# Attention plus two-expert layer: side matmuls in bursts of 3, 3 and 2, row sums every four tiles, values three tiles a step

**Profile.** The page is one execution under the profiler, slowest core; times in us unless marked ns, Lnnn a source line. Parts: engine busy times, 40 slices in busy tenths (PEclk is TensorE's granted clock), DMA queues, the critical chain, the costliest instruction groups (busy, mean ns, idle before and its releaser), DMA issues.

```text
span 2411.5 us, 63708 instructions; the slowest of 8 cores (2402.1 to 2411.5 us)
## 1 busy us (share of the span) xinstructions
PE 1964.1 (81%) x23571; PEld 854.2 (35%) x23728; DVE 913.3 (38%) x1788; ACT 2089.4 (87%) x2312; POOL 453.9 (19%) x515
## 2 busy tenths in 40 slices
PE   4758888998888988889777788878888778887747
PEld 2533334433334433344333333333343223433224
DVE  5833454343443244533222223332343333332344
ACT  4649898998989998899999999899989999999911
POOL 5844342023431143421100000000000000000000
PEclk9879999999999999999999999999999999999977
DMA  9551021021212101222641131111311223110110
GB/s 245 160 104 39 17 41 39 24 56 26 50 29 43 43 24 28 54 61 59 116 95 41 44 90 34 39 39 30 110 41 41 57 66 78 39 41 12 39 55 35
DMA packets 58996, 137.68 MB, mean 57 GB/s; under 512 B 12960, under 2 KB 33856, under 8 KB 52560
## 3 DMA queue, kind: packets, MB, share of 16 engines
q1 hardware_dynamic: 31136, 86.33, 14.5%
q0 software_dynamic: 27568, 47.27, 8.1%
HBM read 112.54 MB, written 33.59 MB: 61 GB/s over the span
## 4 chain that ended last, share of the span: by engine, by line
ACT 43%; PE 29%; issue 14%; DVE 8%; DMA 3%; POOL 1%; ACTq 0%; DVEq 0%; POOLq 0%; SPq 0%
ACT pt L1184 41%; PE psS L656 10%; PE psZ L689 4%; PE psP L598 3%; PE psX L672 3%; PE psP L737 2%; PE psP L590 2%; DMA wv_s<-wv 2%; DVE zr L906 2%; PE psP L725 1%; PE psP L702 1%; PE pn L737 1%; ACT zb L1163 1%; DMA wk_s<-wk 1%; DVE t L921 0%
## 5 line engine op out<-in xcount | busy, mean ns | idle before, releaser
L1184 ACT ACTIVATE pt<-psS 128x1024 bf16<-128x1024 f32 x2048 | 1955.2, 1028 | 146.4 <-PE psS L656 93.0
L656 PE MATMUL psS<-Qb,Kb 64*64 64x512 bf16 x8192 | 840.4, 397 | 276.0 <-ACT pt L1184 259.4
L672 PE MATMUL psX<-pt,Vb 64*64 64x512 bf16 x4096 | 690.8, 382 | 13.0 <-ACT pt L1184 8.6
L672 PE MATMUL psY<-pt,Vb 64*64 64x512 bf16 x4096 | 678.6, 383 | 0.0
L656 PEld LDWEIGHTS psS<-Qb,Kb 64*64 64x64 bf16 x8192 | 271.7, 104 | 932.9 <-issue 900.8
L672 PEld LDWEIGHTS psX<-pt,Vb 64*64 64x64 bf16 x4096 | 247.7, 106 | 105.1 <-issue 34.8
L689 PE MATMUL psZ<-pt,ones_s 128*32 128x512 bf16 x4096 | 274.8, 389 | 0.5 <-ACT pt L1184 0.5
L672 PEld LDWEIGHTS psY<-pt,Vb 64*64 64x64 bf16 x4096 | 224.4, 106 | 0.0
L1269 POOL DMA_DIRECT2D attn_s<-anbuf x32 | 17.9, 560 | 760.3 <-DVE anbuf L943 690.9
L895 DVE COPY xs<-psX 128x512 f32<-128x512 f32 x64 | 44.2, 691 | 278.4 <-PE psY L672 277.7
L689 PEld LDWEIGHTS psZ<-pt,ones_s 128*32 128x32 bf16 x4096 | 87.0, 97 | 143.0 <-issue 89.4
(11 more groups left out here) (170 smaller groups left out, 1682.9 us busy)
## 6 DMA issues: line engine op xcount, KB each, us to landing
Kb<-K_s SPq DMA_DIRECT2D x192, 128.0 KB, 4.1
Vb<-V_s SPq DMA_DIRECT2D x24, 1024.0 KB, 6.0
xb<-x SPq DMA_DIRECT2D x32, 512.0 KB, 5.9
V_s<-vst POOLq DMA_DIRECT2D x64, 128.0 KB, 2.3
x<-x SPq DMA_DIRECT2D x16, 512.0 KB, 9.9
out<-zb POOLq DMA_DIRECT2D x16, 512.0 KB, 4.7
K_s<-Est POOLq DMA_DIRECT2D x32, 128.0 KB, 2.2
K_s<-Ost POOLq DMA_DIRECT2D x32, 128.0 KB, 2.2
```

Source lines behind the costliest of these rows:

```text
L656: mm = te.matmul(psS[kh * 64:kh * 64 + 64, p * 1024 + hd * 512:p * 1024 + hd * 512 + 512], Kb[ks % 3][r:r + 64, k0:k0 + 64], Qb[u % 3][m][ ...
L672: mm = te.matmul(bank[hd * 64:hd * 64 + 64, :], Vb[vs % 2][r:r + 64, j * 128 + hd * 64:j * 128 + hd * 64 + 64], pt[r:r + 64, p0 + hd * 512 ...
L1184: sc.activation(pt[:, r * 1024:r * 1024 + 1024], psS[:, p * 1024:p * 1024 + 1024], AF.Exp, scale=SCALE).then_inc(s_se, 1)
```

**Starting point.**

| what | before |
|---|---|
| time, median of 3 runs | 2419.14 us (2412.66 to 2422.37) |
| profiled execution, its own time | 2413.05 us |
| its span, slowest core | 2411.5 us |
| ScalarE (ACT) busy | 2089.4 us, 87% |
| TensorE matmul (PE) busy | 1964.1 us, 81% |
| VectorE (DVE) busy | 913.3 us, 38% |
| GpSimd (POOL) busy | 453.9 us, 19% |
| first and last start of a unit's exponential | 199.1 us, 2296.5 us |
| mean granted TensorE clock, eight cores | 0.957 to 0.961 of full speed |

**Computes.**

```python
def attention(x):                      # x is layernormed
    q = rope(x @ Wq)                   # 32 half heads of 32
    k = rope(x @ Wk)
    v = x @ Wv                         # 16 heads of 64
    probs = softmax(q @ k.T / sqrt(32))
    w = probs[:, 0::2] - lam * probs[:, 1::2]
    attn = w @ v
    attn = attn * rsqrt(mean(attn**2) + EPS) * subln_g * (1 - LAMBDA_INIT)
    return attn @ Wo

def experts(x):                        # x is layernormed
    weights = softmax(x @ gate_w)
    top, idx = top_k(weights, 2)
    e0 = silu(x @ w0.T + b0)
    e1 = silu(x @ w1.T + b1)
    return e0 * top[0] * (idx[0] == 0) + e1 * top[1] * (idx[1] == 1)

x = x + attention(layernorm(x))
x = x + experts(layernorm(x))
```

**Patch.**

- Side items go in bursts of 3, 3 and 2 matmuls at steps 2, 4 and 7 of each eight, where it was 4 and 4 at steps 3 and 7. The turning and gate items of a chunk get one burst place each, the gate in two halves.
- The sums are taken four tiles at a time, in a step that has no values, and a value step may hold three tiles where it held two.
- VectorE reads the sums at step 1 (33) and the value accumulators at step 3 (35), and there at once inverts and spreads the sums, where it did all the reading at step 1 (33), inverted at 4 (38) and spread at 5 (39). The second map, the squares and the mean are together at step 8.
- The inversion is one addition of 64 x 16, a reciprocal and four copies that are waited for once, where it was four additions of 32 x 16, each waited for, and a reciprocal.
- The first tile of a new group of 32 comes at the earliest 6 steps after its scores (was 4); the norms move from step 26 to 25, the roots from 14 and 17 to 18 and 21, the finishing from 22 to 27.

```diff
-GROUP = 8
+GROUP = 4
-BURSTS = tuple(range(3, US, 4))
-NORM_STEP = 26
-ROOT_STEPS = (14, 17)
+BURSTS = (2, 4, 7)
+CUTS = (0, 3, 6, NCH)
+NORM_STEP = 25
+ROOT_STEPS = (18, 21)
...
+def burst_of(u, ls):
+
+    slot, r = ls // 8, ls % 8
+    places = (3, 4, 7) if slot == 3 and norm_of(u) else BURSTS
+    return (slot, places.index(r)) if u < NU and r in places else (None, None)
...
-def part_of(labels, half):
-
+def part_of(u, ls):
+
+    slot, b = burst_of(u, ls)
+    labels = side_of(u, slot) if slot is not None else ()
+    if len(labels) == 1:
+        return labels[0], CUTS[b], CUTS[b + 1]
     if len(labels) == 2:
-        return labels[half], 0, NCH
-    if len(labels) == 1:
-        return labels[0], 4 * half, 4 * half + 4
+        c, s = tail_slot(u, slot)
+        n = 3 * (s - 9) + b
+        if n < 16:
+            t, n = n // 4, n % 4
+            if n < 2:
+                return ("t", c, t, n), 0, NCH
+            return ("g", c, t), 4 * n - 8, 4 * n - 4
     return None, 0, 0
...
-            while k < NTL and k <= i - 2 and len(due) < 2:
-                if k % NT == 0 and k > 0 and i < k + 4:
+            while k < NTL and k <= i - 2 and len(due) < 3:
+                if k % NT == 0 and k > 0 and i < k + 6:
...
-        def take_group(n):
+        def take_sums(n):
+            if n % 2 == 0 and n >= 2:
+                ve.wait_ge(s_can, n // 2)
+            ve.wait_ge(s_zb, (n + 1) * NT // GROUP)
+            ve.transpose(zt[:, :], psZ[:, :]).then_inc(s_zf, 1)
+            ve.wait_ge(s_zf, n + 1)
+
+        def take_values(n):
             ve.wait_ge(s_satt, (n + 1) * NT)
             step(ve.tensor_copy(xs[:, :], psX[:, :]))
             ve.tensor_tensor(asum[:, :], xs[:, :], psY[:, :], op=ALU.add).then_inc(s_xy, 1)
-            ve.wait_ge(s_zb, (n + 1) * NT // GROUP)
-            ve.transpose(zt[:, :], psZ[:, :]).then_inc(s_zf, 1)
-            ve.wait_ge(s_zf, n + 1)
 
         def invert():
 
             zt3 = zt.rearrange("p (b r) -> p b r", r=32)
-            for g in range(4):
-                h0 = 32 * (g // 2)
-                step(ve.tensor_tensor(zr[32 * g:32 * g + 32, :], zt3[h0:h0 + 32, :, 0],
-                                      zt3[h0 + 64:h0 + 96, :, 0], op=ALU.add))
-            step(ve.reciprocal(zr[:, :], zr[:, :]))
+            step(ve.tensor_tensor(zr[0:64, :], zt3[0:64, :, 0], zt3[64:128, :, 0], op=ALU.add))
+            step(ve.reciprocal(zr[0:64, :], zr[0:64, :]))
+            for part in range(4):
+                h0 = 32 * (part // 2)
+                i = ve.tensor_copy(zq[32 * part:32 * part + 32, :], zr[h0:h0 + 32, :])
+            step(i)
...
             if ls == 1 and u >= 1:
-                take_group(2 * u - 1)
+                take_sums(2 * u - 1)
             if ls == 33 and u < NU:
-                take_group(2 * u)
...
+                take_sums(2 * u)
+            if ls == 3 and u >= 1:
+                take_values(2 * u - 1)
+            if ls == 35 and u < NU:
+                take_values(2 * u)
+            if (ls == 3 and u >= 1) or (ls == 35 and u < NU):
                 invert()
-            if (ls == 5 and u >= 1) or (ls == 39 and u < NU):
-                spread(zr)
-            if ls == 6 and u >= 1:
+                spread(zq)
+            label, lo, hi = part_of(u, ls)
+            if label and hi == NCH:
+                take(label)
...
+            if ls == 8 and u >= 1:
                 second_map(u - 1)
-            if ls == 7 and u >= 1:
                 turn_squares(u - 1)
-            if ls == 8 and u >= 1:
                 mean_square()
...
-            if ls == 22 and u >= 1:
+            if ls == 27 and u >= 1:
                 finish_unit(u - 1)
```

More of the change, by code:

```diff
@@ L91, in chunk_stored @@
     return 16 * sum(1 for v in range(u + 1) if ORDER[v][1] == qc and v % 2 == b)
-def burst_of(ls):
-    return (BURSTS.index(ls) // 2, BURSTS.index(ls) % 2) if ls in BURSTS else (None, None)
 def norm_of(u):
@@ L158, in value_order @@
         u, ls = i // US, i % US
-        slot, half = burst_of(ls)
-        busy = u < NU and slot is not None and part_of(side_of(u, slot), half)[0]
+        busy = part_of(u, ls)[0]
         due, group = [], None
@@ L203, in use_numbers @@
         for ls in range(US):
-            k, half = burst_of(ls)
             if ls == NORM_STEP and norm_of(u):
                 add(("n",) + norm_of(u))
[L207 to L210, removed]
+            label, lo, hi = part_of(u, ls)
+            if label and lo == 0:
+                add(label)
     last = len(use)
@@ L369, in build_program @@
     zp = sb(st, "zp", [128, 16], F32)
-    zr = sb(st, "zr", [128, 16], F32)
+    zr = sb(st, "zr", [64, 16], F32)
+    zq = sb(st, "zq", [128, 16], F32)
     zm = sb(st, "zm", [128, 16], F32)
@@ L765, in tensor_program @@
                 norms(norm_of(u)[0], norm_of(u)[1])
[L766 to L770, removed]
+            label, lo, hi = part_of(u, ls)
+            if label:
+                side(label, lo, hi)
         te.wait_ge(s_se, NTL)
@@ L1059, in vector_program @@
             if ls == 1 and u >= 1:
-                take_group(2 * u - 1)
+                take_sums(2 * u - 1)
             if ls == 33 and u < NU:
-                take_group(2 * u)
[L1063 to L1070, removed]
-                invert()
-            if (ls == 5 and u >= 1) or (ls == 39 and u < NU):
-                spread(zr)
-            if ls == 6 and u >= 1:
+                take_sums(2 * u)
[4 more added lines that the diff above has]
+            if (ls == 3 and u >= 1) or (ls == 35 and u < NU):
+                invert()
+                spread(zq)
+            label, lo, hi = part_of(u, ls)
+            if label and hi == NCH:
+                take(label)
+            slot, b = burst_of(u, ls)
+            if b == 2 and tail_slot(u, slot)[0] is not None:
+                after(*tail_slot(u, slot))
+            if ls == 8 and u >= 1:
                 second_map(u - 1)
-            if ls == 7 and u >= 1:
                 turn_squares(u - 1)
-            if ls == 8 and u >= 1:
                 mean_square()
@@ L1191, in scalar_program @@
                 shift_root(norm_of(u)[0])
-            slot, half = burst_of(ls)
-            if u < NU and half == 0 and tail_slot(u, slot)[0] is not None:
+            slot, b = burst_of(u, ls)
+            if b == 1 and tail_slot(u, slot)[0] is not None:
                 between(*tail_slot(u, slot))
```

**Forecast.** ScalarE's exponentials were taken to bound the loop of units; of 77.7 us of waits for scores some 45 come back and 10 are lost to the tighter bank: 35 us less, 2419 to 2384 us, 8 times in 10 between 2360 and 2414.

**After the run.** Change in run time: -3.0%.

| what | before | after |
|---|---|---|
| time, median | 2416.01 us (2412.66 to 2422.37, 4 runs) | 2344.51 us (2341.27 to 2345.01, 4 runs) |
| ratio, 95% interval | | 0.9698 (0.9673 to 0.9723) |
| span, slowest core | 2411.5 us | 2343.5 us |
| first and last start of an exponential | 164.5 and 2296.5 us | 166.1 and 2228.6 us |
| VectorE busy | 913.3 us | 918.8 us |

The loop of units shrank from 2132.0 to 2062.5 us, so it holds all of the gain of the profiled executions (68.0 us). (The 199.1 us given further up as the first start was that of a cut stretch; the loop starts at 164.5 us.) In some executions the cores of one die ran at a lower granted clock and took longer; the times of the experiments leave these out where nothing else is said, and where a profile caught one, a core of the other die is read.

What follows compares the result with a forecast made beforehand.

Steps and rivals of the forecast that it cites:

- what can be won is the listed time of waiting for scores, 77.7 us: Loop of units, bound by ScalarE's exponentials: only their waits for scores, 77.7 us in 125 waits, can be won.
- roughly 1 us of an exponential: ScalarE in the loop: the length of an exponential, which the 1.31 us between scores at a burst of four exceeds.
- The long steps: TensorE's bursts of four, 1.31 us from score to score; bursts of 3, 3, 2 and sums of four bring about 1.1.
- most of the wait at a unit's start would go: Unit's start: four VectorE additions (4.31 us) delay the side bank's reading; most of TensorE's 3.17 us wait should go.
- a doubt: VectorE's inversion at a unit's start: the four copies may be as slow as the additions were.
- two more switches of kind: TensorE changes kind of work five times in eight steps, not three, about 0.25 us each; idle time should carry it.
- The 10 us for the tighter bank: Side bank has three steps to be emptied, not four: 10 us lost.
- Turned items, with two steps: Turned items in the chunk stages have only two steps for the side bank to be emptied.

**Why the direction was right and the size was not.**

What was forecast: 35 us less. Of 77.7 us that ScalarE waits for scores, 45 were to come back, from VectorE's shorter work at a unit's start and from shorter TensorE steps together, and 10 to be lost to a side bank with less time to be emptied. Measured: 71.5 us less (ratio 0.9698, interval 0.9673 to 0.9723).

**The main cause** is that TensorE's steps became even. A round of eight steps held two bursts of four and a sum of eight tiles, each making a step of 1.3 us; it now has bursts of 3, 3 and 2 and two sums of four, and in a typical stretch no step is over 1.11 us. Scores then come with less delay, and in such a stretch the exponentials start 0.93 us after one another instead of 1.00. A start is late here when it comes more than 0.913 us after the one before, the pace of exponentials whose scores are ready; late starts by under 0.6 us each fell from 148.2 to 62.3 us over the loop. With the new bursts and sums, but VectorE's inversion and second map as before, they were 60.4 us and the kernel took 2364.98 us, some 50 of the 71.5 us; the new inversion and its order gave the other 20.

**Neither half gained by itself what both did.** The new bursts alone took about 2467 us (2.2% slower than before), the sums of four with three-tile value steps alone 2405.7 us (0.4% faster). In the first the sum of eight stands right ahead of a burst, 2.41 us for two steps; in the second each burst of four still costs 0.37 us. I read this as one long step being enough to use up the lead that two score buffers give; that lead itself was not varied, and the kernel with both also reads the values two steps later and gives a new group of tiles six steps instead of four, which was not tried apart. Their share looks small by TensorE's waits for the reading of the values, 9.6 us with the sums alone and at most 1.2 us with the bursts alone.

**The step that failed first is that what can be won is the listed time of waiting for scores, 77.7 us.** That list counts only longer moments in which ScalarE runs nothing. An exponential lasts 1.03 us, but the next starts 0.913 us after the start of the one before if its scores are there; one whose scores come just in time loses this overlap without any idle time, and one that comes a little later shows a gap under 0.15 us, which the list leaves out. Against a 0.913 us pace the loop lost 263.1 us, more than three times the listed waits. These even grew, over the whole loop from 93.0 to 107.5 us, in the faster kernel; what fell was the unlisted gaps (48.0 to 2.6 us) and the lost overlap (the exponentials' busy time, 1955.2 to 1920.4 us). The same error sat in "roughly 1 us of an exponential": that was the pace of a stretch that was already being held back. The Trainium skill, page "ScalarE: Activation LUTs", section "What ACT_TABLE_LOAD costs", states that successive activations overlap by about 93 ns; here it is some 0.12 us (1.03 less 0.913), somewhat more.

**The long steps** were named as a cause with the right mechanism and the right new length (1.1 us), but priced within the 45 us, together with VectorE's work; they were worth about 86 us of late starts. That the total came out on the right side at all rests on this second cause.

**That most of the wait at a unit's start would go was wrong.** TensorE's wait for VectorE to empty the side bank stayed, at 2.42 us where 3.17 us was read before, and one in the middle of units grew (late starts there, in units 0 to 14, from 6.9 to 37.9 us). TensorE's waits for the reading of keys and queries went from 18.2 us (6 times) to 36.1 (15 times), and late starts of 0.6 us and more from 114.9 to 131.3 us. The four copies take 3.61 us while GpSimd works, much as the four additions did with 4.31 us, and they stand ahead of the reading at both places, as the additions did. The prediction had this as a doubt and gave it no price. With the inversion put behind the reading the kernel takes 2294.66 us, 50 us less again.

**The fears.** TensorE did carry the two more switches of kind in a round: six steps read from the changed kernel's trace average 0.96 us with them. But that is more than 0.913, so in such a stretch TensorE now sets the pace; it holds 56% of the chain that ended last, where it held 29%. The 10 us for the tighter bank were too few for VectorE's work as it was: with the new bursts and sums and the old inversion, late starts of 0.6 us and more in the units with projections (0 to 14) rose from 47.8 to 92.1 us. The new inversion left 75.0, and putting it behind the reading 17.5. So three steps to empty the bank cost little once no held-up work stands ahead of the reading; TensorE's waits for keys and queries are then 10.0 us. Turned items, with two steps, are waited for longer: TensorE waits 10.0 us for their reading in that kernel and 7.5 us in the changed one, where it was 0.3 us before.

One figure ahead of the prediction was read from a cut stretch: the loop begins at 164.5 us, not 199.1. Read from there, the 77.7 us would have been 93.0, by three more waits, the longest of 11.3 us as the loop starts; the failed step would have been the same.

**What to carry to other kernels.**

Price a wait on a saturated engine by the time from start to start against its undisturbed pace, not by a list of its waits: input that comes just in time already costs the overlap. In a round with two buffers, look at all long steps together; here one kind that was left kept most of the gain away. And put small VectorE work that waits for GpSimd behind whatever frees a resource that another engine needs.

**What the runs showed of the hardware that was not expected.**

The waits for the bank left TensorE slower for a while. In the changed kernel, around the wait of 2.42 us (columns: us, busy time and count of PE, PEld, DVE, ACT and POOL, granted clock, DMA share, GB/s):

```profile
957.00:963.50 6.50, 4.28 (x61) 1.68 (x62) 5.89 (x9) 5.72 (x7) 3.88 (x5) 1.00 0.78 223
963.50:967.00 3.50, 3.14 (x23) 1.01 (x23) 3.08 (x6) 1.02 (x1) 0.00 (x0) 0.57 0.00 0
967.00:971.00 4.00, 3.84 (x48) 1.27 (x45) 1.32 (x7) 3.28 (x4) 0.00 (x0) 0.95 0.00 0
```

The granted clock is 1.00 up to the wait, 0.57 right behind it (mostly the lower level of 1.2 GHz) and 0.95 after that; the scores at 965.15 us took 0.64 us instead of 0.41. So a wait of 2.4 us for a bank also cost the steps behind it. The same fall stands at each of the 18 idle stretches of 1.7 to 2.9 us that TensorE has between 200 and 1040 us of this kernel; it is no rule for every wait, for two of 3.5 and 2.5 us, at 1457 and 2042 us, show none.

The mean of 363 ns for a copy of 32 x 16 is a mixture. In the changed kernel 203 of the 256 copies ran with no GpSimd instruction beside them and took 161 to 170 ns; the other 53 took 1.12 us on average, up to 2.65 us where they met two of GpSimd's multiplications for the squares. Beside GpSimd's issuing of DMAs alone, with the inversion moved, 80 copies took 0.21 us on average. So it is not their size that sets their time, but what GpSimd does just then.
